# A wait in front of every scatter, and of five more gathers, on GpSimd

**Profiler page.** How to read it: one execution, slowest core, us unless ns; L and a number is a source line. 1 busy time by engine, 2 the same in 40 slices (tenths; PEclk the granted TensorE clock), 3 DMA queues, 4 the chain that set the end, 5 groups by cost and what they waited for, 6 DMA issues and landing times. The chain is left out here.

```text
span 400.4 us, 8909 instructions
## 1 busy us (share of the span) xinstructions
PE 326.8 (82%) x2366; PEld 293.0 (73%) x2366; DVE 269.8 (67%) x920; ACT 210.0 (52%) x501; POOL 221.6 (55%) x263
## 2 busy tenths in 40 slices
PE   8796999999970689899999999659699999999000
PEld 7685899999960667677777778649589999998000
DVE  4893677776640588696889976888457776765026
ACT  3843566666730546638565773463256666775002
POOL 4016555566664374663737978750755556656612
PEclk9578999999995598999999999956699999999655
DMA  6791111111111500000000000010111111111154
GB/s 165 209 326 55 42 42 43 40 41 49 48 42 39 210 1 2 0 2 0 2 0 3 0 0 2 2 76 31 51 36 42 36 42 47 43 40 41 46 193 135
DMA packets 18675, 22.23 MB, mean 56 GB/s; under 512 B 4115, under 2 KB 13509, under 8 KB 18629
## 3 DMA queue, kind: packets, MB, share of 16 engines
q1 hardware_dynamic: 13092, 11.18, 9.3%
q0 software_dynamic: 4096, 8.40, 7.0%
q10 hardware_dynamic: 1440, 2.11, 1.4%
HBM read 14.33 MB, written 7.34 MB: 54 GB/s over the span
## 5 line engine op out<-in xcount | busy, mean ns | idle before, releaser
L479 POOL DMA_INDIRECT XG<-xn_rows,rows_in x64 | 62.3, 973 | 76.5 <-DMA XG<-xn_rows,rows_in 31.2
L793 PE MATMUL PS<-XT_all,W1B 128*128 x624 | 87.7, 285 | 8.4 <-DVE XT_all L1454 8.2
L793 PEld LDWEIGHTS PS<-XT_all,W1B 128*128 128x128 f32 x624 | 78.2, 197 | 11.7 <-issue 10.9
L489 POOL DMA_INDIRECT y_rows<-YS,rows_out x64 | 63.2, 987 | 37.2 <-DMA y_rows<-YS,rows_out 27.9
L805 PE MATMUL PS<-H,W2B 128*128 128x128 f32 x624 | 83.6, 278 | 0.0
L1121 ACT ACTIVATE H<-PS,W1B 128x128 f32<-128x128 f32 x156 | 48.8, 364 | 55.4 <-PE PS L793 55.1
L805 PEld LDWEIGHTS PS<-H,W2B 128*128 128x128 f32 x624 | 77.0, 194 | 0.3
L1484 DVE COPY W2B<-W2S 128x513 f32 x78 | 35.2, 451 | 39.6 <-DVE YT_all L1475 35.1
L1111 ACT ACTIVATE W1B<-W1S 128x516 f32 x78 | 49.4, 633 | 22.2 <-DMA W2S<-in_L_ffn_W 8.1
L650 PE MATMUL PS<-ones 128*128 128x128 f32 x236 | 40.7, 350 | 16.4 <-DMA YT_all<-y_rows 15.3
L650 PEld LDWEIGHTS PS<-ones 128*128 128x128 f32 x236 | 39.6, 264 | 17.5 <-DMA YT_all<-y_rows 15.5
(11 more groups left out here) (204 smaller groups left out, 551.0 us busy)
## 6 DMA issues: line engine op xcount, KB each, us to landing
YT_all<-y_rows SPq DMA_DIRECT2D x8, 512.0 KB, 5.0
W1S<-in_L_ffn_W SPq DMA_DIRECT2D x1, 2048.0 KB, 11.7
W2S<-in_L_ffn_W SPq DMA_DIRECT2D x8, 256.0 KB, 8.0
xn_rows<-XN ACTq DMA_DIRECT2D x8, 256.0 KB, 4.4
X<-in_L_attn_x SPq DMA_DIRECT2D x4, 256.0 KB, 4.6
XG<-xn_rows,rows_in POOLq DMA_INDIRECT x64, 2.6
y_rows<-YS,rows_out POOLq DMA_INDIRECT x64, 2.2
out_x<-X SPq DMA_DIRECT2D x4, 256.0 KB, 2.4
```

The lines of the kernel that those rows point to most:

```text
L479: g.indirect_dma_start(out=XG[:, u, :], out_offset=None, in_=xn_dram, in_offset=bass.IndirectOffsetOnAxis(ap=rows_in[:, i:i + 1], axis=0), ...
L489: g.indirect_dma_start(out=y_dram, in_=YS[:, u, :], in_offset=None, out_offset=bass.IndirectOffsetOnAxis(ap=rows_out[:, i:i + 1], axis=0), ...
L793: last = mm(PS[2 + 2 * half + j % 2][:, c * P:(c + 1) * P], W1B[w][:, h * P:(h + 1) * P], XT_all[:, ds(start, P)], start=True, stop=True)
```

**Starting point.**

| | before |
|---|---|
| median of 3 executions (lowest to highest) | 402.52 us (402.17 to 404.15) |
| the profiled execution: its time | 402.19 us |
| its span in the trace | 400.4 us |
| POOL busy | 221.6 us (55%) |
| PE busy | 326.8 us (82%) |
| gathers, line 479, x64 | 62.3 us busy, 973 ns each, 76.5 us idle before them |
| scatters, line 489, x64 | 63.2 us busy, 987 ns each, 37.2 us idle before them |

**Task.**

```python
def _moe(x, Wr, br, W1, b1, W2, b2):          # x: 4 x 512 tokens, D = 128; E = 8, H = 512
    logits = xt @ Wr + br
    top_vals, top_idx = jax.lax.top_k(logits, 2)
    ...
    gate = jax.nn.softmax(sparse_logits, axis=-1)
    h = jax.nn.relu(jnp.einsum('td,edh->teh', xt, W1) + b1)
    y = jnp.einsum('teh,ehd->ted', h, W2) + b2
    out = jnp.einsum('ted,te->td', y, gate)
...
x = x + 0.5 * ffn(layernorm(x))
x = x + attn(layernorm(x))                    # the state-space layer
x = x + 0.5 * ffn(layernorm(x))
```

**Patch.** The wait for `s_ysc` moves from in front of each group of scatters to in front of each scatter; 14 of the 18 groups hold two tiles. The wait for `s_rows` moves into the loop of gathers: it stands in front of the first gather, and again in front of the fourth to the eighth. Which values are waited for is the same.

```diff
--- before.py
+++ after.py
@@ -76,6 +76,7 @@
 GROUP_OF = [g for g, tiles in enumerate(ARRIVALS) for _ in tiles]
 LEAVES = [(t, t + 1) for t in range(0, DENSE - 4, 2)] + [(t,) for t in range(DENSE - 4, DENSE)]
 FINAL = ((0, 4), (4, 8), (8, 12), (12, 14), (14, 16))
+FIRST_ROW = 3
 TURN_AT = (1, 2, 5, 3, 4)
 LEAVE_STEP = [tiles[-1] + NE for tiles in LEAVES]
 
@@ -468,13 +469,15 @@
             def experts(layer):
 
                 pool.wait_ge(s_xnd, 16 * BATCH * (layer + 1))
-                pool.wait_ge(s_rows, layer + 1)
 
                 for i in range(DENSE):
                     u = i % XG_RING
                     if i >= XG_RING:
 
                         pool.wait_ge(s_xt, layer * len(ARRIVALS) + GROUP_OF[i - XG_RING] + 1)
+                    elif i == 0 or i >= FIRST_ROW:
+
+                        pool.wait_ge(s_rows, layer + 1)
                     transfer_written()
                     g.indirect_dma_start(out=XG[:, u, :], out_offset=None, in_=xn_dram,
                                          in_offset=bass.IndirectOffsetOnAxis(ap=rows_in[:, i:i + 1], axis=0),
@@ -482,9 +485,9 @@
                                          ).then_inc(s_gath[u], 16)
 
                 for m, tiles in enumerate(LEAVES):
-                    pool.wait_ge(s_ysc, layer * len(LEAVES) + m + 1)
                     for i in tiles:
                         u = i % YS_RING
+                        pool.wait_ge(s_ysc, layer * len(LEAVES) + m + 1)
                         transfer_written()
                         g.indirect_dma_start(out=y_dram, in_=YS[:, u, :], in_offset=None,
                                              out_offset=bass.IndirectOffsetOnAxis(ap=rows_out[:, i:i + 1], axis=0),
```

**After the run.** New time over old: 1.0412, so slower.

With the change the kernel takes 419.61 us (median of 9, 419.32 to 421.92), beside 403.44 us (median of 10, 402.17 to 404.15) for the kernel before in the same comparison. The ratio is 1.0412, with a 95% interval of 1.0392 to 1.0432: slower by 4.1%. The medians differ by 16.2 us, and the time lies inside the predicted range of 415.5 to 420.5 us.

A forecast was written before the change was run, and what follows sets the result against it. POOL was taken to set the pace: 19 added waits x 0.45 us gave 8.6 us in the first layer, 7.7 us in the second after 0.9 us taken up; 402.5 + 16.3 = 418.8 us, range 415.5 to 420.5 us.

The forecast's parts named there:

- POOL issues without a hole, so what is added to it is added to the layer: First expert layer: POOL's 32 gathers and 32 scatters set the pace; the outputs' load waits for the last scatter; +8.6 us.
- 0.75 - 0.30 = 0.45 us for each added wait: Between POOL transfers: 0.30 us waiting only for the previous transfer, 0.75 us also for a tile; 19 x 0.45 a layer.
- It is the price of one more wait as an instruction of its own, whether or not there is anything to wait for: On POOL: a separate wait instruction costs 0.45 us even where the tile had long been ready.
- the way to the other side: If 0.75 us belongs to a new tile's first transfer, fulfilled added waits are free: 402.5 us; within 0.5%: 0.03.
- Two holes behind TensorE in the second layer take up 0.9 us of it: Second layer: two gathers' longer waits behind PE's transposes, 0.62 and 0.29 us over usual, absorb part: 8.6 - 0.9 = 7.7 us.
- In the first layer there is no hole: First layer: POOL has no hole to take up any added time, so the full +8.6 us is paid.
- 8.6 and 7.7 us: Added time forecast for the first and second expert layer; sum 16.3 us.

The follow-up runs named there:

- the swapped order: Against the kernel after the change: at the 19 added places per layer, the previous-transfer wait is written first, then the tile or rows wait; 403.28 us.

**Why the prediction was right, and which step of it was not.**

- *POOL issues without a hole, so what is added to it is added to the layer.* Right. In the first layer the last scatter starts 9.22 us later, while TensorE's last transposes start only 2.3 us later. With the added waits at the gathers alone the kernel took 407.34 us, at the scatters alone 415.56 us (403.0 us before); the parts, 4.3 and 12.4 us, add up to the whole.
- *0.75 - 0.30 = 0.45 us for each added wait.* The size was right at all 38 places but one: the eighteenth scatter of the second layer already had a hole of 1.67 us, which became 2.94 us, 0.8 us more than 0.45 explains. Why it did so stays open.
- *It is the price of one more wait as an instruction of its own, whether or not there is anything to wait for.* This step failed in one half. That lateness has no part in it was right: with a wait for row numbers that had been ready for over 50 us in its place, the kernel took 415.89 us. That an instruction of its own costs 0.45 us was wrong: in the other order there are as many instructions and no loss. What costs is that the wait which is met last, for the previous transfer, stands on the separate instruction: the transfer behind it then starts 0.70 us after that wait is passed. The kernel before could not tell these apart, since every transfer with two waits had the one for the previous transfer on the separate instruction (85 records at line 465; none at lines 485 and 477, where the other wait of such a transfer is written). The number came out because the change writes its added waits in that same order; in the other order the same forecast would have missed by the whole 16 us, and so far it was luck.
- *An added wait already fulfilled is passed while the previous transfer is under way, and the time stays.* This was the way to the other side, tied to a wrong condition, that the 0.75 us belong to the first transfer that touches a new tile. It does happen, with the wait passed even before the previous transfer starts, but not because a tile is new or old: it happens when the fulfilled wait is the separate instruction and the last one rides on the transfer.
- *Two holes behind TensorE in the second layer take up 0.9 us of it.* Half wrong. The hole of 1.37 us in front of the fifteenth gather went and took up 0.62 us. The one of 1.04 us in front of the twenty-third took up nothing: it was no wait for TensorE but moved to the eleventh gather, by as many POOL instructions (24) as the change had added ahead of it. The idle time within that layer's gathers grew by 1.60 us, which is five times 0.445 less the one hole of 0.62 us.
- *In the first layer there is no hole.* Right before the change; after it there is a new one, 1.12 us in place of 0.75 us in front of the nineteenth gather. Layer by layer the sum had 8.6 and 7.7 us; the trace shows 9.22 and 8.09 us. The first is over by this 0.37 us and by transfers that took 0.30 us longer; in the second the 0.8 us at the eighteenth scatter and the 0.29 us that nothing took up were for the most part made up for by transfers that took 0.7 us less. That these errors stayed small together is luck too.

In the swapped order the separate wait at each of the 38 places is passed 0.21 to 0.26 us before the transfer ahead of it starts, and the transfer behind it starts 0.30 us after that one's end. Behind a separate wait that is met last the transfer starts 0.70 us after that wait. In the first layer of the swapped order the third scatter stands between two separate waits, and the second of these, though long met, is passed 0.51 us after the first (83.55 and 83.04 us), 0.21 us before that scatter starts. That most of the 0.70 us is the time in which POOL takes up the transfer, and that this time is hidden behind the previous transfer when the last wait rides on the transfer, is the author's estimate from these rows; no record shows the taking up itself.

**What to carry to other kernels.**

A row that shows a long and a short gap between like instructions prices a difference, but not yet its cause: look in the compiled program for which wait stands on which instruction before a price is put on "one more wait". On an engine that issues back to back, keep the wait that is met last on the instruction itself, and let waits that were met earlier stand ahead of it; here the order of two lines was worth the whole 16.6 us. It was tried only where the other wait had already been met; the transfers that had two waits in the kernel before were left as they were.

**What was not expected of the hardware.**

In the kernel before, in the changed one and in all four experiments there is a hole in front of the eighteenth scatter of the second layer that no wait in the trace explains. It is 1.67 us before, 1.67 us with the gathers alone and 1.73 us with the swapped order, where that scatter carries the wait for the previous transfer itself. Where this wait stands on a separate instruction it is 2.94 us, in three kernels: after the change, with the scatters alone (371.40) and with the wait for the row numbers (373.65). The POOL timelines of these two:

```profile
371.40 0.98 POOL L489 DMA_INDIRECT y_rows<-YS,rows_out  x1 [2.94 <-issue]
```

```profile
373.65 0.98 POOL L491 DMA_INDIRECT y_rows<-YS,rows_out  x1 [2.94 <-issue]
```

What the hole is stays open; no run was made for it. It did not move when 10, 28 or 38 instructions were added to the program, so it goes with the transfer rather than with a place in the instruction stream, as far as these runs show.

The hole of 1.04 us among the gathers of the second layer does the opposite. In the kernel before it stands at the twenty-third gather; with the waits added at the gathers alone (10 instructions more ahead of it) at the eighteenth; with those added at the scatters alone, of either kind (14 more), at the sixteenth; with all of them (24 more), in either order, at the eleventh. At two instructions a gather that is one and the same place in all six kernels: the 325th of POOL's instructions in the trace. The new hole of 1.12 us in the first layer stands at the 69th, 256 instructions earlier, in the three kernels where a transfer falls there; in the other three a separate wait falls there, and the gather behind it has no more than its usual 0.75 us. With the added scatter waits alone:

```profile
310.72 0.95 POOL L479 DMA_INDIRECT XG<-xn_rows,rows_in  x1 [1.04 <-PE PS L778]
```

What happens at that place is not shown; the view names TensorE as the releaser in some of the kernels and none in others.
